# Attention block on eight cores: the row of negative maxima made ahead of the turning of v at tile 29

## Chip, cores and metric

The kernel runs on all 8 cores of one Trainium2 chip, one image of a batch of eight per core, with no exchange between the cores. The metric is the device time in microseconds (us) of the slowest core.

## What is computed

Per image: x has 1024 positions (32 x 32) and 768 channels. In short:

```python
x_n = group_norm(x, groups=32)                      # per image
qkv = x_n @ qkv_w + qkv_b                           # 768 -> 3 * 768
q, k, v = split(qkv)                                # 12 heads of 64
q, k = rope(q), rope(k)                             # t * cos + rot_half(t) * sin
attn = softmax((q * 64 ** -0.5) @ k.T)              # 1024 x 1024 for each head
y = x + (attn @ v) @ proj_w + proj_b
```

All is fp32. The kernel keeps that precision by splitting operands into a high and a low part (tiles named _hi and _lo, or a and b of q and k), both in the rounded format fp32r, and by adding the products that matter.

## The kernel before

The program is written by hand for five instruction queues (PE, ScalarE, VectorE, GpSimd, SyncE), each in its own order, joined by semaphores with counts that are constants. The order of each queue is the order of the calls in its loop. No scheduler moves anything.

The 12 heads are worked on as 6 pairs. A pair has 32 tiles: 2 heads x 2 halves of 512 queries (a unit) x 8 blocks of 128 keys. In tile i of pair p, PE does in this order (lines 1167 to 1197):

- `scores` of the tile two ahead: two multiplies into one of three buffers st (lines 1068 and 1069). For the first tile of a unit it waits until the row of negative maxima of that unit lies in qb. In tile 30 the tile two ahead is the first of the next pair.
- the jobs on bank pair `by` that `Y_PLAN` lists for this tile, the row excepted: "max" (line 1111, scores once more, for their maxima), "sum" (lines 1121 and 1122, column sums of the exponentials). Jobs take the two banks of by in turn.
- what `X_PLAN` lists on bank bx: products of the next pair's projection (line 1006), or "tr", the turning of v (lines 1049 and 1051): eight small multiplies that put v of one head with keys on the partitions.
- the job "row" (line 1117): four multiplies that spread neg_m, the negative maxima of 512 queries, along one row of a bank of by. It waits for `negm_done`, that is for VectorE's reduction of the eight maxima to neg_m (line 841).
- `values`: exponentials times v, high part into u1 (line 1081) and low part into u2 (line 1087).

Tile 29 of pairs 0 to 4 has all of it: the sum of unit 2, the turning of v of the next pair's first head, and the row for the next pair's first unit. The last two maxima that this row needs are jobs of tile 28. Tile 29 of the last pair has no turning and no row.

The other engines at that place. ScalarE: the exponentials of tile 31 (lines 620 and 621), then the copy of the row from by into qb (`minus_max_row`, line 658), then the high part of v from bx into vs (`v_hi`, line 652), then the sum's row into t (line 670), then the exponentials of the next pair's first tile. VectorE: neg_m (line 841), p_lo of tile 30 (line 813, the low part of the exponentials), in pairs 0 to 3 the low part of a weight (line 802), then the low part of v (`v_lo`, line 827), which waits for `v_hi`, then p_lo of tile 31, for which the second values multiply of tile 31 waits. GpSimd (POOL) adds up the exponentials (lines 529 to 542) and splits the sums (line 547). In the last pair, VectorE splits att, the attention's output, into high and low for the last projection (line 865), in part while POOL works.

Of the kernel before, what the change touches and what calls it, by code (L numbers as in the profile page):

```python
# [49 lines left out]
def x_plan(pair):  # L50
    return LAST_X_PLAN if pair == LAST else X_PLAN if pair else FIRST_X_PLAN
# [54 lines left out]
def mx(head, half, i, nxt=0):  # L106

    return ("max", nxt, head, half, i)


def row(head, half, nxt=0):

    return ("row", nxt, head, half)
# [5 lines left out]
for _i, _jobs in {  # L119
    0: [mx(0, 1, 0), mx(0, 1, 1)], 1: [mx(0, 1, 2), mx(0, 1, 3)], 2: [mx(0, 1, 4), mx(0, 1, 5)],  # L120
    3: [mx(0, 1, 6), mx(0, 1, 7)], 4: [row(0, 1)], 5: [mx(1, 0, 0)], 6: [("sum", -1)], 7: [mx(1, 0, 1)],
    8: [mx(1, 0, 2)], 9: [mx(1, 0, 3), mx(1, 0, 4)], 10: [mx(1, 0, 5)], 11: [mx(1, 0, 6), mx(1, 0, 7)],
    12: [row(1, 0)], 13: [("sum", 0), mx(1, 1, 0)], 14: [mx(1, 1, 1)], 15: [mx(1, 1, 2), mx(1, 1, 3)],
    17: [mx(1, 1, 4), mx(1, 1, 5)], 19: [mx(1, 1, 6), mx(1, 1, 7)], 20: [row(1, 1)], 23: [("sum", 1)],
    25: [mx(0, 0, 0, 1), mx(0, 0, 1, 1)], 26: [mx(0, 0, 2, 1), mx(0, 0, 3, 1)],
    27: [mx(0, 0, 4, 1), mx(0, 0, 5, 1)], 28: [mx(0, 0, 6, 1), mx(0, 0, 7, 1)], 29: [("sum", 2), row(0, 0, 1)],
}.items():
    Y_PLAN[_i] = _jobs


def y_jobs_at(pair, i):

    named = []
    for j in Y_PLAN[i]:
        if j[0] == "sum":
            if (pair or j[1] >= 0) and (pair, j[1]) != (LAST, 2):
                named.append(("sum", pair * UNITS + j[1]))
        elif pair + j[1] < PAIRS:
            named.append((j[0], pair + j[1], *j[2:]))
    if (pair, i) == (LAST, LAST_SUM):  # L140
        named.append(("sum", LAST_UNIT - 1))

    return sorted(named, key=lambda j: j[0] == "row")
# [35 lines left out]
def build(nc, xT, wqkv, bqkv, ropeT, wp, bp, out):  # L179
# [12 lines left out]
    with ExitStack() as ctx:  # L192
# [80 lines left out]
        def y_bank(job):  # L273

            return Y_AT[job] % 2, Y_AT[job] // 2
# [721 lines left out]
        def _(pe):  # L997
# [11 lines left out]
            def project(o, e, half, first, last):  # L1009
                for i in range(first, last):  # L1010
                    if i == 0:

                        pe.wait_ge(x_free, X_AT[o, e, half])
                        pe.wait_ge(wlo_done, W_AT[o, e] + 1)
                    m = product(o, e, i, half, bx[:])
                    if i == PROD - 1:
                        m.then_inc(x_done, 1)
# [36 lines left out]
            def scores(p, i):  # L1054
                u, k = divmod(i, KT)
                h, half, n = u // HALVES, u % HALVES, p * TILES + i
                if k == 0:
                    for o in "qk":
                        pe.wait_ge(set_load[h][o], (p + 1) * SET[o])
                    pe.wait_ge(kb_load[h], p * 16 + 16)  # L1060

                    bank, n_before = y_bank(("row", p, h, half))
                    pe.wait_ge(y_free[bank], n_before + 1)
                if n >= ST:

                    pe.wait_ge(lo_done, n - ST + 1)
                key, qs = slice(k * P, k * P + P), slice(half * Q, half * Q + Q)
                t_.matmul(st[:, n % ST], ka[h][:, key], qa[h][:, qs], start=True, stop=False)  # L1068
                t_.matmul(st[:, n % ST], kb[h][:, key], qb[h][:, qs],  # L1069
                          start=False, stop=True).then_inc(st_done, 1)  # L1070
# [26 lines left out]
            def y_job(j):  # L1097

                bank, n_before = y_bank(j)
                if n_before:  # L1100
                    pe.wait_ge(y_free[bank], n_before)
                if j[0] == "max":
                    _, e, h, half, i = j

                    early = (e, h, half) == (0, 0, 0)
                    queries, keys = (hi["q"][0:D, :], hi["k"][0:D, :]) if early else (qa[h][:], ka[h][:])
                    if i == 0 and (half == 0 or (e, h) == (0, 0)):
                        for o in "qk":
                            pe.wait_ge(*((qkhi_done[o], e + 1) if early else (set_load[h][o], (e + 1) * SET[o])))
                    qt, kh = half * 4 + i // 2, i % 2  # L1110
                    m = t_.matmul(by[:, bank], queries[:, qt * P:qt * P + P], keys[:, kh * Q:kh * Q + Q],  # L1111
                                  start=True, stop=True)
                elif j[0] == "row":
                    _, e, h, half = j
                    pe.wait_ge(negm_done, e * UNITS + 2 * h + half + 1)
                    for i in range(4):
                        m = t_.matmul(by[:, bank, i * P:i * P + P], neg_m[:, i:i + 1].to_broadcast([P, P]),  # L1117
                                      ident_r[:], start=True, stop=True)
                else:
                    pe.wait_ge(sumlo_done, j[1] + 1)  # L1120
                    t_.matmul(by[:, bank], ones[:], sum_hi[:], start=True, stop=False)
                    m = t_.matmul(by[:, bank], ones[:], sum_lo[:], start=False, stop=True)
                m.then_inc(y_done[bank], 1)
# [43 lines left out]
            for p in range(PAIRS):  # L1167
                e, nxt = p + 1, p < LAST
                done = {}

                for i in range(TILES):
                    if i < TILES - 2 or nxt:
                        scores(p + (i + 2) // TILES, (i + 2) % TILES)

                    jobs = y_jobs_at(p, i)
                    for j in jobs:
                        if j[0] != "row":
                            y_job(j)
                    for o, which, n in x_plan(p).get(i, ()):
                        if o == "tr":  # L1180
                            transpose_v(p + which, n)
                        else:
                            first = done.get((o, which), 0)
                            done[o, which] = first + n
                            project(o, e, which, first, first + n)
                    for j in jobs:
                        if j[0] == "row":
                            y_job(j)


                    if i % KT:
                        values(p, i)
                    if p == LAST:
                        for job, first, last in OUT_PLAN[i]:
                            out_part(job, first, last)
                    if i % KT == 0:
                        values(p, i)
# [67 lines left out]
```

## Time and profile before

| | |
|---|---|
| median of 3 runs | 522.62 us (522.29 to 524.79) |
| the profiled execution | 524.28 us |
| span of its slowest core (core 4) | 522.5 us |
| spans of the eight cores | 517.4 to 522.5 us |
| mean granted TensorE clock of a core | 0.990 to 1.000 |
| PE busy / weight loads busy | 484.8 / 374.0 us |
| VectorE / POOL / ScalarE busy | 413.6 / 361.1 / 348.8 us |

The profile is one execution, taken on its slowest core. The span runs from the first to the last instruction of that core; the execution's time has some 1.8 us around it. All moments are us from the span's start. PEld is PE's weight load, which overlaps its multiplies. A line of the timeline is an instruction or a run of like ones: its start, how long it took, engine, line of the program, operation, out<-in, and in brackets for how long its engine stood idle before it and what ended that. The ends of PE's multiplies are modelled: in a full stream each is shown with 0.4 us, though they start every 0.23 us.

### The profile page before, as it was taken

What the parts mean: (1) busy time and instruction counts of PE and PEld (TensorE: products, weight loads), DVE (VectorE), ACT (ScalarE), POOL (GpSimd) and SP (SyncE); (2) the same over time, 40 slices, a digit from 0 to 9 for tenths busy, and PEclk for the clock granted to TensorE, in tenths of its full rate; (3) what the DMA queues carried; (4) which work ended last, traced back from release to release, by engine and by line L of the source; (5) the groups of instructions that cost most, each with busy time, mean ns of one, the idle gap of its engine ahead of it and who ended that gap; (6) DMA issues with size and microseconds to landing.
All of it is one profiled execution on the core that took longest, in us unless ns stands there. A gap on an engine that the chain in (4) does not pass through costs nothing.

```text
span 522.5 us, 7063 instructions; the slowest of 8 cores (517.4 to 522.5 us)
## 1 busy us (share of the span) xinstructions
PE 484.8 (93%) x2104; PEld 374.0 (72%) x2104; DVE 413.6 (79%) x625; ACT 348.8 (67%) x606; POOL 361.1 (69%) x273
## 2 busy tenths in 40 slices
PE   0899999989999999999999999999999886999997
PEld 0678578666887777887778878678777554878785
DVE  4676679988788988779888897997798799674665
ACT  0443368878778687877787687878778885554630
POOL 6000049987759998688998599995989987535610
PEclk9999999999999999999999999999999978999999
DMA  8726620330622335214315226162136445100006
GB/s 199 213 64 162 157 72 31 82 82 21 153 72 71 85 78 114 84 45 122 72 45 129 72 72 135 28 151 62 53 81 184 91 115 197 62 1 1 21 12 241
DMA packets 24229, 48.72 MB, mean 93 GB/s; under 512 B 9344, under 2 KB 9344, under 8 KB 24192
## 3 DMA queue, kind: packets, MB, share of 16 engines
q1 hardware_dynamic: 24192, 48.28, 36.2%
q8 instruction: 17, 0.28, 0.2%
q14 instruction: 20, 0.16, 0.1%
HBM read 19.80 MB, written 3.19 MB: 44 GB/s over the span
## 4 chain that ended last, share of the span: by engine, by line
PE 62%; DVE 12%; ACT 9%; issue 8%; POOL 5%; DMA 3%; SPq 1%; ACTq 0%; DVEq 0%; POOLq 0%
PE bx L1006 14%; PE bx L1024 7%; PE by L1111 6%; PE u L1087 6%; PE st L1068 5%; PE u L1081 5%; PE st L1069 5%; DVE maxes L834 3%; PE st L1006 3%; DMA att<-xT 2%; ACT st L621 2%; DVE p_lo L813 2%; ACT p_hi L620 2%; PE by L1117 2%; PE st L1024 2%
## 5 line engine op out<-in xcount | busy, mean ns | idle before, releaser
L620 ACT ACTIVATE p_hi<-st 128x512 fp32r<-128x512 f32 x192 | 114.8, 598 | 81.0 <-PE st L1069 78.4
L813 DVE TENSOR_TENSOR p_lo<-st,p_hi 128x512 fp32r<-128x512 f32 x192 | 130.6, 682 | 25.1 <-ACT st L621 24.6
L834 DVE TENSOR_REDUCE maxes<-by 128x1 f32<-128x512 f32 x192 | 124.5, 682 | 23.8 <-PE by L1111 23.6
L534 POOL TENSOR_TENSOR acc<-acc,p_hi 128x512 f32<-128x512 f32 x92 | 126.6, 1397 | 20.3 <-ACT p_hi L620 14.3
L621 ACT ACTIVATE st<-st 128x512 f32<-128x512 f32 x192 | 114.4, 596 | 0.0
L529 POOL TENSOR_TENSOR acc<-p_hi 128x512 f32<-128x512 f32 x46 | 64.5, 1424 | 48.8 <-ACT p_hi L620 47.6
L1087 PE MATMUL u<-p_lo,vs 128*128 128x512 f32 x192 | 78.6, 409 | 4.2 <-DVE p_lo L813 2.3
L1081 PE MATMUL u<-p_hi,vs 128*128 128x512 f32 x192 | 77.9, 405 | 2.0 <-issue 1.9
L1068 PE MATMUL st<-qa,ka 128*128 128x512 f32 x192 | 76.4, 398 | 2.6 <-ACT qb L658 2.6
L1069 PE MATMUL st<-qb,kb 128*128 128x512 f32 x192 | 75.8, 395 | 0.0
L1111 PE MATMUL by<-ka,qa 128*128 128x512 f32 x184 | 65.3, 410 | 5.4 <-DVE maxes L834 4.9
L1006 PE MATMUL bx<-xn_hi,w_hi 128*128 128x512 f32 x174 | 68.5, 393 | 0.2 <-DVE w_lo L802 0.2
L1006 PE MATMUL bx<-xn_lo,w_hi 128*128 128x512 f32 x174 | 68.3, 393 | 0.0
L1006 PE MATMUL bx<-xn_hi,w_lo 128*128 128x512 f32 x174 | 68.3, 392 | 0.0
L1087 PEld LDWEIGHTS u<-p_lo,vs 128*128 128x128 f32 x192 | 36.7, 191 | 18.5 <-DVE p_lo L813 6.9
L1111 PEld LDWEIGHTS by<-ka,qa 128*128 128x128 f32 x184 | 35.0, 190 | 20.7 <-DVE maxes L834 13.1
L547 POOL TENSOR_TENSOR sum_lo<-acc_sum,sum_hi 128x512 fp32r<-128x512 f32 x23 | 30.7, 1334 | 23.5 <-ACT sum_hi L686 23.2
L1068 PEld LDWEIGHTS st<-qa,ka 128*128 128x128 f32 x192 | 36.5, 190 | 11.8 <-issue 4.7
L1081 PEld LDWEIGHTS u<-p_hi,vs 128*128 128x128 f32 x192 | 36.6, 191 | 10.5 <-issue 4.3
L1069 PEld LDWEIGHTS st<-qb,kb 128*128 128x128 f32 x192 | 36.5, 190 | 8.2
L1006 PEld LDWEIGHTS bx<-xn_hi,w_hi 128*128 128x128 f32 x174 | 32.7, 188 | 8.5 <-ACT raw_k L634 0.7
L1006 PEld LDWEIGHTS bx<-xn_hi,w_lo 128*128 128x128 f32 x174 | 32.7, 188 | 7.2
(215 smaller groups left out, 804.0 us busy)
## 6 DMA issues: line engine op xcount, KB each, us to landing
w_raw<-wqkv SPq DMA_DIRECT2D x16, 384.0 KB, 3.3
ka<-k_hi SPq DMA_DIRECT2D x24, 256.0 KB, 4.6
att<-xT SPq DMA_DIRECT2D x6, 512.0 KB, 10.2
rot<-raw_q SPq DMA_DIRECT2D x48, 64.0 KB, 2.0
qa<-q_hi SPq DMA_DIRECT2D x12, 256.0 KB, 3.0
qb<-q_hi SPq DMA_DIRECT2D x12, 256.0 KB, 3.7
qa<-raw_q SPq DMA_DIRECT2D x12, 256.0 KB, 4.3
kb<-raw_k SPq DMA_DIRECT2D x12, 256.0 KB, 4.4
```

The lines of the kernel that those rows point to most:

```text
L529: m = g.tensor_tensor(acc[:, j], p_hi[:, j], p_hi[:, 2 + j], ALU.add)
L534: m = g.tensor_tensor(acc[:, j], acc[:, j], p_hi[:, 2 * r + j], ALU.add)
L620: a.activation(p_hi[:, k], st[:, n % ST], ACT.Exp, scale=SCALE).then_inc(hi_done, 1)
L621: a.activation(st[:, n % ST], st[:, n % ST], ACT.Exp, scale=SCALE).then_inc(exp_done, 1)
L813: v.tensor_tensor(p_lo[:, n % (KT // 2)], st[:, n % ST], p_hi[:, i % KT], ALU.subtract).then_inc(lo_done, 1)
L834: v.tensor_reduce(maxes[:, i // 2, i % 2:i % 2 + 1], by[:, bank], AX.X, ALU.max, negate=True).then_inc(y_free[bank], 1)
L1006: return t_.matmul(bank, wt[:, t * P:t * P + P], xt[:, t * N + half * Q:t * N + half * Q + Q], start=i == 0, stop=i == PROD - 1)
L1068: t_.matmul(st[:, n % ST], ka[h][:, key], qa[h][:, qs], start=True, stop=False)
L1069: t_.matmul(st[:, n % ST], kb[h][:, key], qb[h][:, qs], start=False, stop=True).then_inc(st_done, 1)
L1081: t_.matmul(u1[:], vs[h][:, k, 0:2 * D], p_hi[:, k], start=k == 0, stop=k == KT - 1)
L1087: t_.matmul(u2[:], vs[h][:, k, D:3 * D], p_lo[:, n % (KT // 2)], start=k == 0, stop=k == KT - 1).then_inc(pv_done, 1)
L1111: m = t_.matmul(by[:, bank], queries[:, qt * P:qt * P + P], keys[:, kh * Q:kh * Q + Q], start=True, stop=True)
```

## The change

At tile 29 the row is made behind the other by jobs and ahead of what stands on bx; at all other tiles it stays where it was. The table `Y_PLAN` is as before, and the code of no other engine is touched.

```diff
+ROW_AHEAD = 29
...
                     for j in jobs:
                         if j[0] != "row":
                             y_job(j)
+                    if i == ROW_AHEAD:
+                        for j in jobs:
+                            if j[0] == "row":
+                                y_job(j)
                     for o, which, n in x_plan(p).get(i, ()):
                         if o == "tr":
                             transpose_v(p + which, n)
                         else:
                             first = done.get((o, which), 0)
                             done[o, which] = first + n
                             project(o, e, which, first, first + n)
-                    for j in jobs:
-                        if j[0] == "row":
-                            y_job(j)
+                    if i != ROW_AHEAD:
+                        for j in jobs:
+                            if j[0] == "row":
+                                y_job(j)
```

PE's queue at tiles 29 and 30 of pair 0, before. by<-sum_hi and by<-sum_lo are the sum, bx<-ident,raw_v the turning of v, by<-ident_r,neg_m the row, u the values, st the scores (the second pair of them belongs to the next pair's first tile):

```order
L1068 MATMUL st<-qa,ka 128x512
L1069 MATMUL st<-qb,kb 128x512
L1121 MATMUL by<-sum_hi,ones 128x512
L1122 MATMUL by<-sum_lo,ones 128x512
L1049 MATMUL bx<-ident,raw_v 128x64
L1051 MATMUL bx<-ident,raw_v 128x64 x7
L1117 MATMUL by<-ident_r,neg_m 128x128 x4
L1081 MATMUL u<-p_hi,vs 128x512
L1087 MATMUL u<-p_lo,vs 128x512
L1068 MATMUL st<-qa,ka 128x512
L1069 MATMUL st<-qb,kb 128x512
```

The same place of PE's queue now (each line number is three higher):

```order
L1071 MATMUL st<-qa,ka 128x512
L1072 MATMUL st<-qb,kb 128x512
L1124 MATMUL by<-sum_hi,ones 128x512
L1125 MATMUL by<-sum_lo,ones 128x512
L1120 MATMUL by<-ident_r,neg_m 128x128 x4
L1052 MATMUL bx<-ident,raw_v 128x64
L1054 MATMUL bx<-ident,raw_v 128x64 x7
L1084 MATMUL u<-p_hi,vs 128x512
L1090 MATMUL u<-p_lo,vs 128x512
L1071 MATMUL st<-qa,ka 128x512
L1072 MATMUL st<-qb,kb 128x512
```

The four multiplies of the row stand ahead of the eight that turn v, and nothing else has moved; pairs 1 to 4 read the same. ScalarE's queue at this place is the same in both kernels, the row's copy (qb) ahead of that of v (vs):

```order
L620 ACTIVATE p_hi<-st 128x512
L621 ACTIVATE st<-st 128x512
L658 CAST qb<-by 1x512
L652 CAST vs<-bx 128x8x64
L670 COPY t<-by 1x512
L620 ACTIVATE p_hi<-st 128x512
```

So before, PE filled bx ahead of by where ScalarE empties by ahead of bx; now both have by first.

## Rows read from the trace of the kernel before

**Rows 1.** The page: its first line, and busy time by engine.

```profile
span 522.5 us, 7063 instructions; the slowest of 8 cores (517.4 to 522.5 us)
...
PE 484.8 (93%) x2104; PEld 374.0 (72%) x2104; DVE 413.6 (79%) x625; ACT 348.8 (67%) x606; POOL 361.1 (69%) x273
```

**Rows 2.** The chain of waits: start, us and what, second change of pair.

```profile
197.72 0.58 ACT qb L658
198.30 0.25 issue
198.55 0.47 PE st L1068
```

**Rows 3.** PE's waits, 125 to 480 us: us in all, times, longest.

```profile
PE st L1068 <- ACT qb L658: 1.8, 5, 0.4
```

**Rows 4.** Timeline (start, us, engine, instruction [idle before <-releaser]), second change of pair.

```profile
196.14 0.16 DVE L841 TENSOR_REDUCE neg_m<-maxes 128x4 fp32r<-128x8 f32 x1
...
196.22 0.43 PE L1049 MATMUL bx<-ident,raw_v 64*128 64x64 f32 x2
...
196.47 0.60 ACT L621 ACTIVATE st<-st 128x512 f32<-128x512 f32 x1
196.49 0.59 PE L1051 MATMUL bx<-ident,raw_v 64*128 64x64 f32 x7
...
197.02 0.66 PE L1117 MATMUL by<-ident_r,neg_m 128*128 128x128 f32 x4
...
197.51 0.44 PE L1081 MATMUL u<-p_hi,vs 128*128 128x512 f32 x1
...
197.80 0.40 PE L1087 MATMUL u<-p_lo,vs 128*128 128x512 f32 x1
198.32 0.59 ACT L652 CAST vs<-bx 128x512 fp32r<-128x512 f32 x1
...
199.54 0.68 DVE L813 TENSOR_TENSOR p_lo<-st,p_hi 128x512 fp32r<-128x512 f32 x1
...
200.28 0.50 PE L1087 MATMUL u<-p_lo,vs 128*128 128x512 f32 x1
...
200.62 0.40 PE L1068 MATMUL st<-qa,ka 128*128 128x512 f32 x1
```

**Rows 5.** Timeline, a row that waits for neg_m, tile 12 of pair 3.

```profile
301.24 0.16 DVE L841 TENSOR_REDUCE neg_m<-maxes 128x4 fp32r<-128x8 f32 x1
...
301.52 0.52 PEld L1117 LDWEIGHTS by<-ident_r,neg_m 128*128 128x128 f32 x4 [0.65 <-issue]
301.55 0.63 PE L1117 MATMUL by<-ident_r,neg_m 128*128 128x128 f32 x4 [0.26 <-DVE neg_m L841]
```

**Rows 6.** Timeline, the row at tile 12 of pair 0.

```profile
92.18 0.52 PEld L1117 LDWEIGHTS by<-ident_r,neg_m 128*128 128x128 f32 x4 [1.12 <-DVE maxes L834]
```

**Rows 7.** Busy us (calls) of PE, PEld, DVE, ACT, POOL; granted clock; DMA.

```profile
190.00:200.00 10.00, 9.63 (x48) 7.11 (x47) 8.82 (x15) 8.50 (x15) 9.63 (x8) 1.00 0.11 28
420.00:428.00 8.00, 6.24 (x20) 4.44 (x19) 7.97 (x11) 5.81 (x11) 6.77 (x6) 0.75 0.43 130
```

**Rows 8.** Timeline of POOL behind the fourth change of pair.

```profile
348.40 1.30 POOL L547 TENSOR_TENSOR sum_lo<-acc_sum,sum_hi 128x512 fp32r<-128x512 f32 x1 [0.68 <-ACT sum_hi L686]
```

**Rows 9.** Timelines of POOL and of VectorE (DVE) in the last pair.

```profile
391.00 3.00 POOL L529 TENSOR_TENSOR acc<-p_hi 128x512 f32<-128x512 f32 x2
...
420.76 1.30 POOL L547 TENSOR_TENSOR sum_lo<-acc_sum,sum_hi 128x512 fp32r<-128x512 f32 x1
...
420.44 2.17 DVE L865 TENSOR_TENSOR w_hi<-att,xn_hi 128x512 fp32r<-128x512 f32 x1
422.53 0.68 DVE L865 TENSOR_TENSOR w_lo<-att,xn_hi 128x512 fp32r<-128x512 f32 x1
```

**Rows 10.** The chain of waits: multiplies of 512 columns, ahead of and in the last pair.

```profile
404.06 0.23 PE st L1068
...
425.26 0.43 PE u L1081
```

## The prediction

> **What bounds the kernel now.** The page's busy shares come first: TensorE (PE) is busy 93% of the span, the others 67 to 79% [rows 1], so what is removed must be a moment at which PE stands still. The profiled core is the slowest, with a span of 522.5 us, and the eight run from 517.4 us up [rows 1]; this kernel's time is the worst of eight cores that differ by up to 5 us. Then the chain of waits around a change of pair, where the diff acts. There the chain leaves PE behind the row's multiplies: ScalarE's copy of the row into qb for 0.58 us, then 0.25 us of "issue", then the next pair's first scores [rows 2]. PE's waits name the same thing: the first scores waited for qb five times, once at each change of pair, 1.8 us in all [rows 3].
>
> The timeline of the second change of pair [rows 4] says why; the other four repeat it within some 0.1 us, on every core. I call a moment in it by its time. PE turns v at 196.22 (8 small multiplies), starts the row at 197.02, the values of tile 29 at 197.51 and 197.80, and could then start scores 0.23 us later, at 198.03. It starts them at 198.55, because qb is copied from 197.72 to 198.30. Then p_lo of tile 31 comes late too: VectorE makes it behind the low part of v, which waits for ScalarE's copy of v at 198.32, which stands behind qb. It starts at 199.54, and PE's second values multiply of tile 31 starts at 200.28, the next scores at 200.62. But neg_m, all that the row needs, was ready at 196.14 + 0.16 = 196.30.
>
> **The change, part by part.** Nothing is added or removed: at tile 29 of pairs 0 to 4, four multiplies of the row go ahead of the eight that turn v. Every other engine keeps its order. ScalarE already copies the row before v, so PE's order now meets it. Five places, all of one form.
>
> 1. The new wait. The turning could start at 196.22, the row can't: neg_m ends at 196.30. How soon a waiting row follows neg_m is shown elsewhere, at tile 12: neg_m ended at 301.24 + 0.16 = 301.40, the row's weight load started at 301.52, its first multiply at 301.55 [rows 5], so 0.15 us. Here that gives a row at 196.45, and PE loses 0.23 us. Queued behind it on PE are the turning, then tile 29's values. Bounds: nothing lost, if the lag is hidden, or 1.12 us, as at the row where PE's weight load stood idle longest [rows 6]. I take 0.23, since neg_m and the turning have the same distance at each of the five places.
>
> 2. What follows. Row to the next instruction is 197.51 - 197.02 = 0.49, so the turning starts at 196.94 and, at 0.80 (197.02 - 196.22), the values at 197.74 and 198.03, the first scores at 198.26. Is qb ready? The row ends at 196.45 + 0.63 = 197.08 [rows 5]; ScalarE is free at 196.47 + 0.60 = 197.07. So qb runs from about 197.12 to 197.70, and 0.25 us later, 197.95, the scores are released, 0.31 us before PE gets there. The 0.52 us stall is gone, with its restart cost.
>
> 3. Who is late next. The turning now ends at 196.94 + (196.49 + 0.59 - 196.22) = 197.80, so ScalarE copies v at about 197.85 and no longer at 198.32: 0.47 us earlier, hence the exponentials of the next pair and VectorE's low part of v as well. p_lo of tile 31 then runs 199.07 to 199.76. PE, in steps of 0.23 [rows 10] from 198.26, wants it at its eighth instruction, 198.26 + 7 x 0.23 = 199.87. That is just in time, and the next scores start at 200.10 where they started at 200.62. **One change of pair gains 0.52 us.** Its ends are 0.35 us (only PE's idle of [rows 3], the rest eaten by the new wait) and 0.52 + 0.23 = 0.75 us (the new wait free).
>
> 4. Does it last? After this point the chain of waits stays with PE's multiplies for the next tiles, and the granted clock around the change is 1.00 [rows 7], so they are as long as before. GpSimd (POOL) runs its additions through the change of pair without moving with it, but it has slack behind: its next operation that needs the other engines, the low part of the sum, waits 0.68 us at the fourth change [rows 8], the least of the first four, and more than 0.52. So four times 0.52 is kept: 2.08 us.
>
> 5. The fifth time is different. In the last pair there is no projection left, and VectorE's low part of att takes 2.17 us at 420.44 where the next of the same shape takes 0.68; it ends at 422.61, 0.55 us after a POOL addition that ended at 420.76 + 1.30 = 422.06 [rows 9]. It was held until POOL was done. POOL works from 391.00 to there (first and last row in [rows 9]) with pauses of no more than some 0.15 us, and nothing that it waits for moves at the fifth change. VectorE will ask 0.47 us earlier and be let go at the same moment. So I count the fifth at nothing (bounds 0 and 0.52). The Trainium skill, SBUF — State Buffer, section Who interferes with whom, says that a VectorE instruction with two SBUF inputs contends with a POOL instruction that reads SBUF, and is fully blocked while the other has the shared port pair. By that rule the fifth saving is lost, as the rows have it; without it the sum would be five savings.
>
> Sum: -4 x 0.52 = -2.1 us. The profiled execution took 524.28 us, of which 522.5 are the span [rows 1]; it would be 522.2. That execution was 1.7 us slower than the median of the runs, 522.62, from which I take the same sum: **520.5 us**. A difference of 0.5% of this kernel, 2.6 us, is about what a measurement can tell from none.
>
> **The rivals.**
>
> A. All five last: 5 x 0.52 = 2.6, 520.0 us. For: all five waits are alike. Against: [rows 9].
>
> B. The new wait is free, 0.75 each: four give 519.6, five 518.9. For it speaks that PE is in the midst of the sum's multiply when neg_m ends. Against: the lag in [rows 5] is between neg_m and a weight load that reads neg_m itself.
>
> C. Given back later: the qb wait goes, but the next one (p_lo, a VectorE operation held by POOL as in [rows 9], which happens in every pair, or a DMA) ends when it did. Between no gain and half: 522.6 to 521.6. For: item 3 has p_lo only 0.1 us ahead of need, and POOL's slack at the fourth change is 0.16 us after the gain. Against: most later work starts from PE's or ScalarE's signals and so moves along.
>
> D. Slower: the wait for neg_m grows. It stands ahead of the turning and the values of tile 29, where before 0.80 us of turning covered it. Should VectorE be late with the last two maxima at tile 29, as at tile 12 of pair 0, where PE's weight load stood idle 1.12 us before the row [rows 6], a place loses 1.12 - 0.75 = 0.37 us. The point from which it decides is a wait of 0.75 us. All five times: +1.9, 524.5 us. Against: neg_m ends 0.08 us after the turning's start at each place.
>
> E. The new pause lowers PE's clock. It was 1.00 around the change of pair, with a stall of over 0.3 us in it; in the last pair, where PE was busy 6.24 of 8 us, it was 0.75 on average [rows 7], between 1.2 and 2.4 GHz, and a multiply took 0.43 us, not 0.23 [rows 10]. At that price the 11 projection multiplies after a change cost 2.2 us more, four times: 529.3 us. The Trainium skill, TensorE: Matmul & The Clock Gate, section A second HAM failure mode, has frequent micro-idles bringing the clock down; by that rule more short pauses are worse. Here the pauses become fewer and shorter, which is why I give it little.
>
> That the change doesn't do what it says is excluded: the row stands ahead of the turning at all five places, and no wait was moved to another engine.
>
> **How the numbers follow.** Forecast 0.53, A 0.15, B 0.08, C 0.17, D 0.05, E 0.02. Around each lies what the slowest core does by itself: low-clock stretches in the last pair fall differently on each, and cores differ by 5 us, so I allow some 0.8 us. The range is 519.1 to 522.4: from B's four places less half that spread up to C's upper end. It leaves out D, E, B's five and the outer ends of the spread, some 0.2 together. Faster by over 0.5% means under 520.0: a quarter of the forecast (0.13), half of A (0.08), nearly all of B (0.07): 0.28. Slower by over 0.5%: E and a part of D, 0.04. The rest, 0.68, is within 0.5%.
>
> **What would show it.** Right: at tile 29 the row starts 0.15 us after neg_m and the turning behind it, some 0.7 us later than now; the wait of the first scores for qb is gone and the one of tile 31 for p_lo gone or under 0.1; the distance from the sum's second multiply to the scores of tile 34 falls by 0.52 us; the distance from one change of pair to the next falls by 0.5; in the last pair the held VectorE operation gets longer by 0.47 us and ends no earlier relative to POOL. Wrong: a wait before the row of over 0.3 us (D), a changed clock (E), new waits for VectorE or POOL in mid-pair that add up to the gain (C), or a held operation that has become no longer (A).

## The result and the profile after

The changed kernel took 521.34 us (median of 9 runs, 520.26 to 522.63), the kernel before 523.12 us (9 runs beside them, 522.29 to 524.79). The ratio is 0.9969, with a 95% interval of 0.9959 to 0.9978: 1.6 us less, between 1.2 and 2.1. The prediction had 2.1 us less and 520.5 us. The profiled execution took 521.43 us; its slowest core is again core 4. Line numbers of the changed kernel are three higher than before. The page, its first line and the busy times, to be held against [rows 1]:

```profile
span 519.7 us, 7063 instructions; the slowest of 8 cores (516.9 to 519.7 us)
...
PE 484.4 (93%) x2104; PEld 375.9 (72%) x2104; DVE 415.8 (80%) x625; ACT 349.1 (67%) x606; POOL 360.7 (69%) x273
```

PE's busy time is the same within 0.4 us, so what went was idle time. PE's waits, 120 to 480 us (us in all, times, longest), the lines that concern the copy of the row, p_lo and neg_m:

```profile
PE u L1090 <- DVE p_lo L816: 2.0, 4, 0.6
...
PE by L1120 <- DVE neg_m L844: 1.0, 4, 0.6
```

The five waits for qb of [rows 3] have no line any more. None of the p_lo waits of this list stands at a change of pair: the four are of other tiles, and the kernel before has four of the same kind, 1.6 us. Two of the four for neg_m are new: tile 29 at the second change (below) and at the fourth, 335.33, both 0.15 us; the others are tile 12 and the last pair. At the other changes the row stands at the same distance from neg_m, and this view names no wait. The timeline around the second change of pair (start, us, engine, line, instruction, out<-in, count, idle before and releaser), to be held against [rows 4]:

```profile
194.39 0.16 DVE L844 TENSOR_REDUCE neg_m<-maxes 128x4 fp32r<-128x8 f32 x1
...
194.67 0.52 PEld L1120 LDWEIGHTS by<-ident_r,neg_m 128*128 128x128 f32 x4 [0.56 <-DVE maxes L837]
...
194.70 0.63 PE L1120 MATMUL by<-ident_r,neg_m 128*128 128x128 f32 x4 [0.15 <-DVE neg_m L844]
...
195.26 0.43 PE L1052 MATMUL bx<-ident,raw_v 64*128 64x64 f32 x2
195.37 0.58 ACT L661 CAST qb<-by 1x512 fp32r<-1x512 f32 x1
...
195.53 0.60 PE L1054 MATMUL bx<-ident,raw_v 64*128 64x64 f32 x7
...
196.06 0.50 PE L1084 MATMUL u<-p_hi,vs 128*128 128x512 f32 x1
...
196.16 0.59 ACT L655 CAST vs<-bx 128x512 fp32r<-128x512 f32 x1 [0.22 <-PE bx L1054]
...
196.64 0.40 PE L1071 MATMUL st<-qa,ka 128*128 128x512 f32 x1
...
197.38 0.60 ACT L623 ACTIVATE p_hi<-st 128x512 fp32r<-128x512 f32 x1
197.40 0.68 DVE L816 TENSOR_TENSOR p_lo<-st,p_hi 128x512 fp32r<-128x512 f32 x1
...
198.13 0.19 PEld L1090 LDWEIGHTS u<-p_lo,vs 128*128 128x128 f32 x1
...
198.50 0.40 PE L1071 MATMUL st<-qa,ka 128*128 128x512 f32 x1
```

neg_m starts at 194.39 and the row 0.31 us later, the turning (L1052, L1054) 0.56 us after the row, the values (L1084) 0.80 us after that, and the next pair's first scores (L1071) at 196.64, with no idle time before them. ScalarE stands still for 0.22 us ahead of its copy of v, since it now waits for the turning. The scores of tile 34 start at 198.50. The weights of the values multiply before them are loaded at 198.13, right behind p_lo (197.40 + 0.68 = 198.08), so this load still waits for p_lo (at two other changes of this core the view names that wait, 0.15 us); the multiplies lose nothing by it, since the eight steps from 196.64 to 198.50 are 0.23 us each.

All moments below are counted from the start of neg_m at a change of pair, and each is the median of 32 (eight cores, the first four changes), taken from the timelines. "Values 33" is the start of the low multiply of tile 33's values, the period is the median distance from one change to the next. The last columns are the median time and the ratio to the kernel before. Some executions are slow, with half of the cores at a lower clock: the median is of all executions, the ratio of the fast ones alone (the last kernel's median is 519.03 without its three slow ones of ten).

| kernel | scores 34 | exponentials 32 | values 33 | period | us | ratio (95%) |
|---|---|---|---|---|---|---|
| before | 4.48 | 3.40 | 10.01 | 70.23 | 523.12 | 1 |
| changed | 4.08 | 2.99 | 9.59 | 69.80 | 521.34 | 0.9969 (0.9959 to 0.9978) |
| first four only | 4.08 | 2.99 | 9.60 | 69.82 | 521.83 | 0.9975 (0.9965 to 0.9984) |
| fifth only | 4.48 | 3.40 | 10.00 | 70.39 | 523.58 | 1.0004 (0.9993 to 1.0015) |
| row ahead of the sum | 4.59 | 3.50 | 10.10 | 70.33 | 523.51 | 1.0004 (0.9994 to 1.0014) |
| two turnings, row, six | 4.11 | 3.03 | 9.64 | 69.84 | 521.25 | 0.9958 (0.9946 to 0.9970) |
| old order, p_lo ahead of v | 4.33 | 3.40 | 9.94 | 70.17 | 523.02 | 0.9998 (0.9986 to 1.0010) |
| values, row, turning | 3.79 | 3.06 | 9.61 | 69.87 | 521.67 | 0.9966 (0.9954 to 0.9978) |
| POOL's splits spread | 4.08 | 2.99 | 9.59 | 69.81 | 520.57 | 0.9949 (0.9937 to 0.9961) |
| the same, first four only | 4.08 | 2.99 | 9.59 | 69.80 | 520.54 | 0.9954 (0.9937 to 0.9970) |
| values first, ScalarE reordered | 3.79 | 2.62 | 9.27 | 69.47 | 520.08 | 0.9943 (0.9929 to 0.9957) |
| ScalarE reordered alone | 4.36 | 2.90 | 9.89 | 70.06 | 523.08 | 0.9987 (0.9974 to 1.0001) |
| all together | 3.79 | 2.62 | 9.27 | 69.47 | 519.55 | 0.9931 (0.9910 to 0.9952) |

In the first two lines, a change of pair has become 0.40 us shorter at the scores of tile 34 and 0.42 at the values of tile 33, and it stays so: the period is 0.43 shorter. Four times 0.40 is 1.6 us, the measured difference. The period is the rougher measure: "fifth only" has the code of the kernel before at the first four changes, and its period is 0.16 longer, at the same 10.00 for the values of tile 33. The fifth change gave nothing. POOL and VectorE of core 4 in the last pair, to be held against [rows 9]:

```profile
415.85 1.85 POOL L583 TENSOR_TENSOR xn_lo<-rot,xn_hi 128x768 fp32r<-128x768 f32 x1
417.64 1.30 POOL L550 TENSOR_TENSOR sum_lo<-acc_sum,sum_hi 128x512 fp32r<-128x512 f32 x1
...
416.94 2.55 DVE L868 TENSOR_TENSOR w_hi<-att,xn_hi 128x512 fp32r<-128x512 f32 x1
419.42 0.68 DVE L868 TENSOR_TENSOR w_lo<-att,xn_hi 128x512 fp32r<-128x512 f32 x1
```

VectorE's low part of att (L868, into w_hi's buffer) now lasts 2.55 us, where it lasted 2.17. It asks at 416.94 and is let go at 419.49, 0.55 us after POOL's operation of 417.64 + 1.30 = 418.94 (the sum's low part, L550) has ended. From neg_m the operation goes from 12.55 to between 14.63 and 14.73 in the kernel before (seven cores), and from 12.14 to between 14.56 and 14.70 now (all eight): it starts 0.41 us earlier and ends where it did. The third operation on att stands at 18.9 to 19.0 in both (18.76 on the eighth core of the kernel before, where the first one was not held so long).

The granted clock in two stretches (us; busy us and calls of PE, PEld, DVE, ACT, POOL; clock; DMA share; GB/s), to be held against [rows 7]:

```profile
188.00:198.00 10.00, 9.84 (x49) 7.48 (x48) 9.78 (x16) 8.90 (x17) 9.63 (x8) 1.00 0.08 28
420.00:428.00 8.00, 6.99 (x19) 5.02 (x20) 7.97 (x12) 5.26 (x10) 7.20 (x5) 0.63 0.15 47
```

Around the change of pair the clock is 1.00, as before, with PE busy 9.84 us of 10. In the last pair it is low for a time in both kernels, and not in the same stretches on every core. From neg_m of the fifth change to its last instruction a core takes either 110.5 to 110.8 us (five cores of the kernel before, two of the changed one) or 112.0 to 112.3 us (the other three and six). The longer ones have one more stretch at 1.2 GHz, some 33 us after that neg_m: in 436 to 446 us the clock is 0.83 on core 4 and 1.00 on cores 1 and 7, in both kernels. This difference of 1.6 us between cores is as large as the whole gain, and how it falls on the cores was not explained.

### The profile page after: what moved, and what is told of

Its sections match the earlier page's. It is cut to its first block, busy times and chain, and to the rows that moved or that the text cites. A ratio compares the mean times of both kernels' runs of the same rounds, so it can differ in the third digit from the quotient of the medians.

```text
span 519.7 us, 7063 instructions; the slowest of 8 cores (516.9 to 519.7 us)
## 1 busy us (share of the span) xinstructions
PE 484.4 (93%) x2104; PEld 375.9 (72%) x2104; DVE 415.8 (80%) x625; ACT 349.1 (67%) x606; POOL 360.7 (69%) x273
## 4 chain that ended last, share of the span: by engine, by line
PE 57%; DVE 19%; issue 10%; ACT 8%; DMA 3%; SPq 1%; POOL 1%; ACTq 0%; DVEq 0%; POOLq 0%
PE bx L1009 13%; DVE maxes L837 7%; PE bx L1027 7%; PE u L1090 5%; PE by L1114 5%; PE u L1084 5%; PE st L1072 5%; PE st L1071 5%; DVE p_lo L816 4%; PE st L1009 3%; DMA att<-xT 2%; ACT st L624 2%; DVE raw_k L822 2%; PE by L1120 2%; PE st L1027 2%
## 5 line engine op out<-in xcount | busy, mean ns | idle before, releaser
L837 DVE TENSOR_REDUCE maxes<-by 128x1 f32<-128x512 f32 x192 | 124.6, 682 | 23.4 <-PE by L1114 23.2
L532 POOL TENSOR_TENSOR acc<-p_hi 128x512 f32<-128x512 f32 x46 | 63.0, 1392 | 48.8 <-ACT p_hi L623 47.6
L1084 PE MATMUL u<-p_hi,vs 128*128 128x512 f32 x192 | 78.6, 409 | 1.5 <-issue 1.4
L1071 PE MATMUL st<-qa,ka 128*128 128x512 f32 x192 | 76.7, 400 | 0.8 <-ACT qb L661 0.8
L550 POOL TENSOR_TENSOR sum_lo<-acc_sum,sum_hi 128x512 fp32r<-128x512 f32 x23 | 31.1, 1352 | 20.4 <-ACT sum_hi L689 20.0
L1084 PEld LDWEIGHTS u<-p_hi,vs 128*128 128x128 f32 x192 | 36.8, 191 | 10.1 <-issue 3.4
L1071 PEld LDWEIGHTS st<-qa,ka 128*128 128x128 f32 x192 | 36.8, 191 | 8.4 <-issue 0.9
```

The source lines that it names most:

```text
L532: m = g.tensor_tensor(acc[:, j], p_hi[:, j], p_hi[:, 2 + j], ALU.add)
L837: v.tensor_reduce(maxes[:, i // 2, i % 2:i % 2 + 1], by[:, bank], AX.X, ALU.max, negate=True).then_inc(y_free[bank], 1)
L1084: t_.matmul(u1[:], vs[h][:, k, 0:2 * D], p_hi[:, k], start=k == 0, stop=k == KT - 1)
```

## The experiments

All are edits of the changed kernel, and its line numbers stand in the rows unless the edit moves them.

### Where the gain lies: the first four changes or the fifth

Row ahead at the first four changes, the old order at the fifth:

```diff
-                    if i == ROW_AHEAD:
+                    if i == ROW_AHEAD and p < 4:
...
-                    if i != ROW_AHEAD:
+                    if not (i == ROW_AHEAD and p < 4):
```

> The row goes ahead of the turning of v in pairs 0 to 3 only; at the fifth change of pair the old order stands. Theory (each of the first four changes of pair gives 0.40 us as the changed kernel's trace has it, the fifth is absorbed because a VectorE operation in the last pair is held until POOL's addition ends): the same time as the changed kernel, -1.6 us against before, ratio 0.997; in the last pair the held VectorE operation starts 12.8 us after the sum's second multiply, takes about 2.15 us and ends at 14.9, as in the kernel before. Rival (all five give the same, 0.32 us each): -1.3 us, ratio 0.9975, and the held operation's end is later by 0.4 us, counted from the fifth change, than in the changed kernel.

And only at the fifth, with `p == 4` in the place of `p < 4`:

> The row goes ahead only at the fifth change of pair. Theory (absorbed by POOL): no change, ratio 1.000; the scores of tile 34 come 0.40 us earlier, but the held VectorE operation takes 2.55 and no longer 2.15 us and ends at the same 14.9 us after the sum. Rival (all five alike): -0.3 to -0.4 us, ratio 0.9993, and the operation ends at 14.5. The time alone can hardly tell these apart, the trace can.

The first has 0.9975 and the second 1.0004. By the time alone this decides nothing: the rival's figures, 0.9975 and 0.9993, lie in the intervals too. The traces decide. At the fifth change the second kernel's scores of tile 34 do come at 4.08 and not at 4.48, so PE is ahead there, and it is lost behind. The timeline of its core 5:

```profile
418.77 2.37 DVE L868 TENSOR_TENSOR w_hi<-att,xn_hi 128x512 fp32r<-128x512 f32 x1
...
419.32 1.27 POOL L550 TENSOR_TENSOR sum_lo<-acc_sum,sum_hi 128x512 fp32r<-128x512 f32 x1
```

VectorE's operation asks at 418.77 and ends at 421.14, 0.55 us after POOL's 419.32 + 1.27 = 420.59. It is so on all eight cores: the operation starts at 12.14 to 12.15 and ends at 14.51 to 14.71 from neg_m, where it ended at 14.63 to 14.73 on seven cores of the kernel before. The gain does not come back behind it either. From neg_m of the fifth change to the end, the cores without the further low stretch take 110.63 to 110.75 us here and 110.58 and 110.74 in the changed kernel; with the old order at the fifth change they take 110.51 to 110.73 (before) and 110.68 to 110.77 (first four only). A gain of 0.40 would show.

### How much the wait for neg_m costs

The row is moved ahead of the sum's two multiplies too, so that the whole wait is exposed:

```diff
+                    if i == ROW_AHEAD:
+                        for j in jobs:
+                            if j[0] == "row":
+                                y_job(j)
                     for j in jobs:
                         if j[0] != "row":
                             y_job(j)
-                    if i == ROW_AHEAD:
-                        for j in jobs:
-                            if j[0] == "row":
-                                y_job(j)
```

> At tile 29 the row goes ahead of the sum as well. Theory (the row starts 0.15 us after neg_m whatever stands behind it, and all that is queued behind it is late by the wait): PE stands still about 0.75 us before the row, the sum is made after it, and the scores of tile 34 start 5.0 us after the moment at which the sum's second multiply used to start, against 4.72 before and 4.32 now: four times +0.27 us against before, +1.1 us, ratio 1.002. Rival (all that counts is that the row is early): as the changed kernel, ratio 0.997.

The row still starts 0.31 us after neg_m's start, so neg_m alone sets it; but the sum now stands behind it at 1.06, the turning at 1.39 and the first scores at 2.75. Everything is late (4.59 for the scores of tile 34, 0.11 later than in the kernel before), and the gain is gone: 1.0004. The place where PE waits decides, not the order of row and turning in itself. The size came out smaller than expected, 0.11 us per change and not 0.27; why was not looked for.

This kernel showed a thing at the fifth change that no theory had. The timeline of its core 7:

```profile
417.40 1.83 POOL L583 TENSOR_TENSOR xn_lo<-rot,xn_hi 128x768 fp32r<-128x768 f32 x1
...
419.04 0.74 DVE L868 TENSOR_TENSOR w_hi<-att,xn_hi 128x512 fp32r<-128x512 f32 x1
...
419.19 1.74 POOL L550 TENSOR_TENSOR sum_lo<-acc_sum,sum_hi 128x512 fp32r<-128x512 f32 x1
...
419.70 1.77 DVE L868 TENSOR_TENSOR w_lo<-att,xn_hi 128x512 fp32r<-128x512 f32 x1
```

Here VectorE asks at 419.04, 12.65 us after neg_m. POOL is still in its split of a weight (L583), which ends at 417.40 + 1.83 = 419.23. VectorE's operation ends 0.55 us after that, at 419.78, and has taken 0.74 us; POOL's next one (L550) takes 1.74 us, where it takes 1.27 when VectorE comes behind it. It is so on all eight cores. In the changed kernel VectorE asks earlier within the same split (416.94, the split ends at 415.85 + 1.85 = 417.70), and is held through the split and through L550. VectorE's next operation is held in turn (1.77 us), and the third operation on att comes at 18.82, hardly earlier.

To hide the wait and keep the gain, two of the eight turnings go ahead of the row:

```diff
+            def transpose_v(e, h, row_job=()):
...
                 for t in range(1, KT):
+                    if t == TURN_FIRST and row_job:
+                        y_job(row_job[0])
```

> At tile 29 two of the eight turning multiplies go ahead of the row, to cover the wait for neg_m, the other six behind it. Theory (the wait for neg_m costs 0.22 us a place and can be covered): the row starts at 0.75 us after the sum's second multiply without a wait, the first scores at 2.35 and no longer 2.47, those of tile 34 at about 4.2 and no longer 4.32: 0.1 us a place more, -2.0 us against before, ratio 0.996. Rival (ScalarE's chain row, v, sum now ends last, so PE's 0.1 us is lost again): scores of tile 34 at 4.32 or later, ratio 0.997 as the changed kernel.

The row starts at 0.51 and does not wait. But the first scores come at 2.19, against 2.24: of the 0.23 us of wait that were covered, 0.05 are left. The rest went at the changes between kinds of multiplies: on core 4 the turning in two parts takes 0.42 and 0.52 us where it takes 0.80 in one, and the row 0.59 where it takes 0.56. Scores 34 and period are those of the changed kernel within 0.04 us, which is what the rival had, and the ratio, 0.9958 against 0.9969, has an interval that overlaps the other's.

### What the earlier p_lo is worth alone

The old order on PE, but on VectorE p_lo of tile 31 goes ahead of the low part of v:

```diff
-                    if i in turned_v:
+                    if i in turned_v and i != ROW_AHEAD:
                         v_lo(*turned_v[i])
...
                         p_low(p + (i + 2) // TILES, (i + 2) % TILES)
+                    if i in turned_v and i == ROW_AHEAD:
+                        v_lo(*turned_v[i])
```

> PE keeps the old order (turning of v, then the row); only VectorE is changed: at tile 29 it makes p_lo of tile 31 ahead of the low part of v. Theory (the second wait at a change of pair is p_lo's, because it stands behind v): the first scores stay at 2.41 us after neg_m's start, those of tile 34 come at 4.32 and no longer 4.48: 0.16 us a place, four times kept, -0.6 us, ratio 0.9988. Rival (that wait is not on the chain): 1.000.

The scores of tile 34 came 0.15 us earlier, the values of tile 33 only 0.07, and the ratio is 0.9998. The exponentials of tile 32 had not moved (3.40 and 3.40). So p_lo was a small part of the stall, and what PE gains alone is not kept whole.

### A larger gain on PE

The values of tile 29 go ahead of the row, so that they cover the wait for neg_m; VectorE keeps the order just shown:

```diff
                     if i == ROW_AHEAD:
+                        values(p, i)
                         for j in jobs:
                             if j[0] == "row":
                                 y_job(j)
...
-                    if i % KT:
+                    if i % KT and i != ROW_AHEAD:
                         values(p, i)
```

> At tile 29 PE works in the order sum, values, row, turning, and VectorE makes p_lo of tile 31 ahead of v. So the values cover the wait for neg_m, and the turning covers the copy of the row. Theory (what is left of the loss at a change of pair is the row's wait of 0.22 us, and useful work of one kind covers it without more changes between kinds): the row starts about 0.52 us after neg_m's start with no wait, the first scores at 2.0, those of tile 34 at 3.88 against 4.08 in the changed kernel and 4.48 before: four times 0.6 us, -2.4 us, ratio 0.9954. Rival (the next thing to be late, ScalarE's chain, takes it back): 4.08, ratio 0.997.

At the scores of tile 34 PE is 0.69 us earlier than in the kernel before (3.79). At the values of tile 33 0.40 are left, as in the changed kernel, and the time is the same as its (0.9966). The timeline of core 4, where the 0.29 us go:

```profile
199.44 0.58 ACT L679 COPY t<-u 64x512 f32<-64x512 f32 x1
...
200.06 0.68 DVE L849 TENSOR_TENSOR t<-u,t 64x512 f32<-64x512 f32 x1
...
200.77 0.69 DVE L851 TENSOR_TENSOR att<-u,t 64x512 f32<-64x512 f32 x1
...
201.49 1.29 DVE L837 TENSOR_REDUCE maxes<-by 128x1 f32<-128x512 f32 x2
...
202.39 0.95 PE L1116 MATMUL by<-ka,qa 128*128 128x512 f32 x2
...
202.83 0.19 PEld L1116 LDWEIGHTS by<-ka,qa 128*128 128x128 f32 x1 [0.41 <-DVE maxes L837]
```

ScalarE copies half of u into t (L679), VectorE adds the unit's two halves (L849, L851), and behind these it makes the maxima of tile 32 (L837, from 201.49). PE's second multiply for the maxima of tile 33 (L1116) waits 0.41 us for those. This chain starts on ScalarE, where the copy stands right behind an exponential, and the exponentials had moved only from 3.40 to 3.06. PE ran ahead of it and waited.

### ScalarE's order as well

The theory after this: what is kept of a change is the smaller of PE's gain and ScalarE's. On ScalarE the copy of the sum's row into t goes ahead of the copy of v (the latter waits for the turning, and the sum's row does not); this is added to the kernel before this one:

```diff
-                    if i in turned_v:
+                    if i in turned_v and i != ROW_AHEAD:
                         v_hi(*turned_v[i])
...
                             hi_sum_row(j[1])
+                    if i in turned_v and i == ROW_AHEAD:
+                        v_hi(*turned_v[i])
```

> e6_values_row_turn, and at tile 29 ScalarE copies the sum's row ahead of v, so that it no longer stands still until the turning ends. Theory, formed after e4, e5 and e6 (what is kept of a change of pair is not what PE gains there but the smaller of PE's and ScalarE's gain, since ScalarE's chain exponentials, copy of u1, then VectorE's unit sum and maxima, meets PE again at tile 33): the exponentials of the next pair's first tile start 2.87 us after neg_m's start (3.40 before, 2.99 in the changed kernel, 3.06 in e6), the scores of tile 34 at 3.8 as in e6, and 0.53 us a place is kept: -2.1 us against before, ratio 0.9959; the second values multiply of tile 33 starts at 9.45 (10.01 before, 9.60 in the changed kernel). Rival (only the copy of the row and v on ScalarE count, not the exponentials): as e6, 9.60, ratio 0.9966.

The exponentials came at 2.62, the values of tile 33 at 9.27: 0.74 us earlier than in the kernel before, where PE had gained 0.69 and ScalarE 0.78, and the period is 0.76 shorter. The ratio is 0.9943. The expectation had ScalarE's gain smaller (exponentials at 2.87), and so the whole.

The same edit on ScalarE alone, on top of the changed kernel, is the opposite case: ScalarE's gain without PE's.

> The changed kernel, with ScalarE's copy of the sum's row ahead of that of v at tile 29, and nothing else. Theory (the smaller of the two gains is kept): ScalarE's exponentials start at 2.80 and no longer 2.99, but v is copied 0.4 us later, VectorE's p_lo of tile 31 stands behind it, and PE's scores of tile 34 come at 4.35 against 4.08 in the changed kernel and 4.48 before. PE is now the one with the smaller gain: 0.15 us a place is kept, -0.6 us, ratio 0.9989, 0.002 worse than the changed kernel. Rival (ScalarE's gain alone is what is kept): 0.6 us a place, ratio 0.9954.

It lost most of the gain: 0.9987. The exponentials come early (2.90), but the scores of tile 34 at 4.36. The timeline of core 0 shows how:

```profile
197.56 0.59 ACT L655 CAST vs<-bx 128x512 fp32r<-128x512 f32 x1
...
198.18 0.69 DVE L832 TENSOR_TENSOR vs<-bx,vs 128x512 fp32r<-128x512 f32 x1 [0.36 <-ACT vs L655]
...
198.78 1.45 DVE L818 TENSOR_TENSOR p_lo<-st,p_hi 128x512 fp32r<-128x512 f32 x2
...
199.52 0.50 PE L1092 MATMUL u<-p_lo,vs 128*128 128x512 f32 x1
```

The copy of v (L655) is now at 197.56, so VectorE's low part of v waits for it, p_lo (L818) of tile 31 comes behind that at 198.78 (the row holds it and the next p_lo), and PE's low multiply of the values of tile 31 (L1092) waits 0.42 us. With p_lo ahead of v's low part, as in the kernel before this one, that wait is gone. So the edit on ScalarE pays only together with the one on VectorE.

### The last pair: POOL's splits

In the last pair POOL makes low parts of the output projection's weights (L583) and the sum's low part (L550) just where VectorE wants its low part of att. The table that places the weights' splits is spread otherwise; ScalarE makes the high parts by the same table, so they move too:

```diff
-WP_SPLIT = {0: (0, 1), 2: (2, 3), 8: (4, 5)}
+WP_SPLIT = {0: (0,), 2: (1, 2), 3: (3,), 8: (4, 5)}
```

> The changed kernel, with the second of the two weight splits that ScalarE and POOL make at tile 0 of the last pair moved to tile 2 (and the one of tile 3 to tile 3). Theory (VectorE's low part of att is held by POOL's queue): POOL's split of the sum starts 11.0 us after neg_m's start at the fifth change, not 12.8, and the held operation ends at 12.9, not 14.7. What the POOL work does at tile 2 instead I don't know; the time is between the changed kernel's and 1.8 us less, ratio 0.9935 to 0.997. Rival (it is not held by POOL but takes 2.5 us by itself): it ends at 14.7 as before.

The timeline of core 2 in the last pair:

```profile
414.32 1.84 POOL L583 TENSOR_TENSOR xn_lo<-w_raw,xn_hi 128x768 fp32r<-128x768 f32 x1
...
416.12 1.28 POOL L550 TENSOR_TENSOR sum_lo<-acc_sum,sum_hi 128x512 fp32r<-128x512 f32 x1
...
417.20 0.75 DVE L868 TENSOR_TENSOR w_hi<-att,xn_hi 128x512 fp32r<-128x512 f32 x1
```

POOL has one split less ahead of L550, which ends at 417.40, 0.20 us after VectorE asks; that operation takes 0.75 us and not 2.55. The third operation on att stands at 17.1 to 17.4 instead of 18.9 to 19.0. The time fell to 0.9949, 0.8 us less than the changed kernel's by their medians. Of 1.7 us at this place about half is kept in the time of the slowest core; from neg_m to the end the shortest cores took 109.17 to 109.25 us, 1.4 less than the shortest of the changed kernel (110.58), but others up to 111.50; the third and fourth operations on att are still held (1.22 and 2.34 us, as in the changed kernel, 1.20 and 2.32).

With this table, is the fifth change worth anything? The same, with the row ahead at the first four only:

> As e7_pool_split_late, but the row goes ahead of the turning in pairs 0 to 3 only. Theory (the fifth saving is lost only because POOL holds VectorE): now the fifth counts, and this kernel is slower than e7 by 0.3 to 0.4 us: the operation that was held ends at 13.2 us after neg_m's start and not at 12.9. Rival (the fifth is lost for another reason): both end at the same time after neg_m.

In the timeline the fifth change now carries through: the third operation on att comes at 17.54 to 17.84 here, and at 17.13 to 17.42 with the row ahead at the fifth too, some 0.4 us earlier. From neg_m to the end the shortest cores took 109.53 to 109.62 us here (four cores) and 109.17 to 109.25 there (three). On the slowest core the clock hides it, and the time can't tell the two apart (0.9949 and 0.9954, intervals of 0.0024 and 0.0033).

### All together

Values first, ScalarE's and VectorE's orders, and POOL's spread splits:

> The orders of e9 and the late POOL split of e7 together: values, row, turning on PE, p_lo ahead of v on VectorE, the sum's row ahead of v on ScalarE, the second weight split of the last pair at tile 2. Theory: e7 gave 0.9949 with 0.40 us kept at each of four changes and at the fifth; with 0.53 us at each it is 0.6 us less, ratio 0.9937, and the once held VectorE operation ends about 12.85 us after neg_m's start at the fifth change. Rival (the gains overlap): as e7, 0.9949.

The page's first line:

```profile
span 517.7 us, 7063 instructions; the slowest of 8 cores (512.8 to 517.7 us)
```

0.9931: 519.55 us, 3.6 us less than the kernel before (523.15 in the runs beside it), and the lowest median of all; its interval (0.9910 to 0.9952) overlaps those of the two kernels that it joins and takes in the rival's 0.9949. In the timeline of its slowest core, core 6, the second change of pair:

```profile
193.91 0.40 PE L1088 MATMUL u<-p_hi,vs 128*128 128x512 f32 x1
...
193.91 0.16 DVE L846 TENSOR_REDUCE neg_m<-maxes 128x4 fp32r<-128x8 f32 x1
...
194.37 0.56 PE L1124 MATMUL by<-ident_r,neg_m 128*128 128x128 f32 x4
...
194.96 0.58 ACT L661 CAST qb<-by 1x512 fp32r<-1x512 f32 x1
...
195.79 0.47 PE L1075 MATMUL st<-qa,ka 128*128 128x512 f32 x1
...
196.53 0.60 ACT L623 ACTIVATE p_hi<-st 128x512 fp32r<-128x512 f32 x1
```

The values of tile 29 run while neg_m is made (both at 193.91), so the row at 194.37 waits for nothing; the first scores start at 195.79, 1.88 us after neg_m's start, as soon as qb (194.96 + 0.58, and 0.25 behind it) lets them; the exponentials of tile 32 start at 196.53.

## Why the prediction was right or wrong

- **The new wait** (step 1): forecast at 0.31 us after neg_m's start, measured 0.31 on every core. Right, and the row where a wait of this kind already stood, [rows 5], was the right one to take it from.
- **What follows** (step 2): the first scores were forecast at 2.12 and came at 2.24. The row to the turning takes 0.56 us, where 0.49 was taken from the row's distance to the values; a values multiply to its low part 0.34, where 0.29 was taken. Both times a distance between two kinds of instructions was used for another. The qb wait is gone, as said.
- **Who is late next** (step 3): v's copy was forecast at 1.71, it is at 1.77; the exponentials at 2.93, they are at 2.99; p_lo is waited for by up to 0.19 us, and only in a weight load (some 0.3 before; under 0.1 was forecast). The first two are late by the 0.06 to 0.07 us between row and turning, the scores by all 0.12 of step 2. Scores 34 were forecast at 3.96, they are at 4.08, so **a change of pair gives 0.40 us, not 0.52**. This is the term that missed: the mechanism is the one described, and 0.12 of its 0.52 us did not come. Four times 0.12 is 0.5 us.
- **Does it last** (step 4): yes for this change. The period fell by 0.43. But the reason given was not the whole one: it lasts because the gain of 0.40 on PE met one of 0.41 on ScalarE. The kernels with 0.69 against 0.34, and 0.12 against 0.50, kept 0.40 and 0.12. "Most later work starts from PE's or ScalarE's signals and so moves along" is true only if both have moved. Here the working had looked at PE's gain alone.
- **The fifth change** (step 5): absorbed, as forecast: VectorE asked 0.41 us earlier (0.47 forecast), the held operation grew by 0.38 us on core 4, and it ended with POOL's. The trace of the kernel with the change at the fifth alone shows it, and the kernels with POOL's splits spread show the cause, since POOL's place decides what it is worth. By the rule of the Trainium skill, SBUF — State Buffer, section Who interferes with whom, the operation of VectorE with two SBUF inputs is blocked while POOL's runs. The traces agree: it takes 0.68 us where POOL has finished before it asks, and where it asks during a POOL operation it ends 0.55 us after that one, or 0.55 us after the next if it is passed over (2.17 us on core 4 before, 2.55 now).
- **The sum**: 1.6 us measured (0.9969 x 523.12 = 521.5; the medians differ by 1.8), against 2.1; 0.5 of it is the term of step 3. The rest of the distance to 520.5 is that the kernel before was 523.12 beside these runs, and 522.62 in the three from which the sum was taken. Two ends of the stated range are not those that its own words give: 519.6 less 0.4 is 519.2 and not 519.1, and C's upper end is 522.6 and not 522.4. The result, 521.34, lies in either.
- **The rivals**: A (all five last) is refuted by the traces of the fifth change, not by the times of the two kernels with a part of the change, which fit it too. B (wait free) is not seen at any place. Covering the wait with two turnings buys 0.05 us, covering it with the values, together with the earlier p_lo, brings PE to 0.69, near B's 0.75. C (given back) did not happen in this change; it did in the kernels where PE gained more than ScalarE. D (a wait for neg_m that grows) did not occur: the row stands 0.31 us after neg_m's start at all five changes on all eight cores. E (the clock) did not: no core of either kernel has a stretch below 1.00 between the first change of pair and the fifth.

What is shown: the size at each change of pair, and that the fifth is lost behind POOL. What is argued: that the smaller gain of the two engines is what is kept. It fits the table below within 0.07 us, and the last two kernels were made to test it. The last came as forecast (0.15 us forecast, 0.12 kept). Of the one before it the direction was right and the size not: 0.53 was forecast and 0.74 kept, because ScalarE gained more than forecast. That PE waits at the second maxima of tile 33 is read from one of the kernels. In the kernel with p_lo alone 0.07 us came through where the rule says 0; that is not explained.

| kernel | PE's gain at scores 34 | ScalarE's at exponentials 32 | kept at values 33 |
|---|---|---|---|
| changed | 0.40 | 0.41 | 0.42 |
| two turnings, row, six | 0.37 | 0.37 | 0.37 |
| row ahead of the sum | -0.11 | -0.10 | -0.09 |
| p_lo ahead of v | 0.15 | 0 | 0.07 |
| values, row, turning | 0.69 | 0.34 | 0.40 |
| values first, ScalarE reordered | 0.69 | 0.78 | 0.74 |
| ScalarE reordered alone | 0.12 | 0.50 | 0.12 |

## What to carry to other kernels

When a stall of the busiest engine is removed, follow the second engine through the same edit to the point where both meet again: here about the smaller of the two gains stayed, and a further edit belongs on the engine with the smaller one. Price a moved instruction by its distance to the kind of instruction that will now follow it. Ahead of a place where another engine's queue runs without pauses, count the gain at nothing, and look at that queue's order rather than at the engine that waits.

## What had not been expected of the hardware

- How long before the end of POOL's running operation VectorE asks decides, at one place, whether it gets in behind that operation or only behind the next. The place is the first low part of att in the last pair, in the ten kernels (80 cores) in which POOL's splits stand where they were; VectorE always asks while POOL's second weight split (L583, L580 in the kernel before) runs. On 12 cores it asked 0.19 to 0.25 us before the split ended: it got in, took 0.74 to 0.80 us, and POOL's next operation took 1.72 to 1.76 us. On the other 68 it asked 0.29 to 1.17 us before: POOL's next operation went first and took 1.26 to 1.31 us, and VectorE's took 2.07 to 2.95. So asking 0.10 us later (12.65 us after neg_m and not 12.55) let all eight cores in, where one had been in before. It is no bound for other places: a few us later in the changed kernel VectorE asks some 0.65 us before the end of another split and gets in. Why is open.
- In all 80 cases VectorE's operation ends 0.55 us after the end of the POOL operation that it waited for, whether it lasted 0.74 or 2.95 us. That is less than the 0.68 us that it takes by itself.
- PE pays for changing between kinds of multiplies even with no wait in the list: row to turning 0.56 us, row to values 0.49 us, and cutting the turning in two cost 0.18 us of the 0.23 us of wait that it covered.
